# Two graph layers with a nucleus threshold: the last three chunks of logits read by VectorE in step one, a shorter threshold, and three PSUM banks with a new order in step two

## The diff under test

In step one ScalarE copies only the first four chunks. VectorE takes the other three out of PSUM itself, with the maximum of each as a second result. Three products of the sum of exponentials move from ScalarE and VectorE to GpSimd (`prepare`). `threshold` and `narrow` have fewer operations in a row. Step one turns four groups ahead of the sixth group of `spread`, and ScalarE copies the turned groups later. In step two the logits have three banks and the turned blocks three (before two and four), TensorE's and ScalarE's lists have another order, and the row maximum of tile t+1 comes ahead of the second `bisect`.

```diff
+            copied = 4 if first_step else NC
...
-                LB = [banks[0], banks[1]]
-                TB = [banks[2], banks[3], banks[6], banks[7]]
+                LB = [banks[0], banks[1]] if first_step else [banks[0], banks[1], banks[2]]
+                TB = [banks[2], banks[3], banks[6], banks[7]] if first_step else [banks[3], banks[6], banks[7]]
...
 # TensorE, make_logits
-                            if i >= 2:
-                                pe.wait_ge(sem["logits_stored"], i - 1)
+                            if i >= NLB:
+                                earlier, chunk = divmod(i - NLB, NC)
+                                if chunk < copied:
+                                    pe.wait_ge(sem["logits_stored"], earlier * copied + chunk + 1)
+                                else:
+                                    pe.wait_ge(sem["logits_taken"], earlier * (NC - copied) + chunk - copied + 1)
...
 # TensorE, step one: L(0,1) S0 L(2,3) S1 L(4,5,6), then
-    S2 S3 S4 S5 T0 T1 T2 S6 T3 T4 M0 M1 T5 M2 M3 T6 M4 M5 M6
+    S2 S3 S4 T0 T1 T2 T3 S5 T4 T5 M0 T6 M1 M2 S6 M3 M4 M5 M6
 # TensorE, step two (L make_logits, S spread, T turn, M multiply)
-    L(0..6) T0 S0 S1 T1 T2 S2 T3 S3 M0 S4 S5 M1 T4 M2 T5 T6 M3 S6 M4 M5 M6
+    L(0,1) S0 S1 L(2..6) T0 T1 T2 M0 T3 S2 M1 S3 M2 T4 T5 S4 M3 S5 T6 M4 S6 M5 M6
...
 # ScalarE, step one
-                                store_logits(t + 1, range(2, NC))
+                                store_logits(t + 1, range(2, copied))
...
-                            turned(0, 1)
-                                probe(t + 1, 0, amid_first, lambda: turned(5))
+                                probe(t + 1, 0, lambda: turned(0, 1, 2, 3), lambda: turned(4, 5))
                                 probe(t + 1, 1, lambda: turned(6), nothing)
...
 # ScalarE, step two
-                                count_ties(t - 1)
-                                lift(t - 1)
                                 read_sides(t - 1)
+                                count_ties(t - 1)
+                                lift(t - 1)
...
 # GpSimd
+                    def prepare(t):
+                        pool.wait_ge(sem["exp_ready"], t + 1)
+                        chain.did(pool.tensor_scalar(col(t, "floor"), col(t, "sum"), -(1 - P_NUCLEUS + 1e-7), None, ALU.mult))
+                        chain.did(pool.tensor_scalar(col(t, "target"), col(t, "sum"), P_NUCLEUS, None, ALU.mult))
+                        chain.did(pool.tensor_scalar(col(t, "negtarget"), col(t, "sum"), -P_NUCLEUS, None, ALU.mult))
...
+                        pool.tensor_scalar(col(t, "neglimit"), ...).then_inc(sem["prepared"], 1)
...
 # VectorE, row_max
-                        dve.wait_ge(sem["logits_stored"], (t + 1) * NC)
-                        chain.did(dve.tensor_reduce(col(t, "max"), logits[t % 3][:, 0:N], AX.X, ALU.max))
+                        dve.wait_ge(sem["logits_stored"], (t + 1) * copied)
+                        if first_step:
+                            chain.did(dve.tensor_reduce(highest(t, 0), logits[t % 3][:, 0:s.CHUNKS[copied][0]], AX.X, ALU.max))
+                            for n in range(copied, NC):
...
+                                dve.wait_ge(sem["logits_done"], i + 1)
+                                dve.tensor_scalar(logits[t % 3][:, at:at + w], LB[i % NLB][:, 0:w], 1.0, None,
+                                                  ALU.mult, ALU.max, accum_out=highest(t, n - copied + 1)
+                                                  ).then_inc(sem["logits_taken"], 1)
...
 # VectorE, narrow: four links in a row before, two after
...
 # VectorE, threshold
-                        chain.did(dve.tensor_tensor_scan(incl, ones[:, :], v, col(t, "above"), ALU.mult, ALU.add))
-                        chain.wait()
-                        chain.did(dve.tensor_tensor(excl, incl, v, ALU.subtract))
-                        chain.wait()
-                        chain.did(dve.tensor_scalar(pen[:, 1:BEST], excl[:, 1:BEST], col(t, "target"), BIG,
-                                                    ALU.is_ge, ALU.mult))
-                        chain.wait()
-                        chain.did(dve.tensor_tensor(kept, v, pen, ALU.add))
+                        chain.did(dve.tensor_tensor_scan(excl, ones[:, :], before(t), col(t, "negabove"),
+                                                         ALU.mult, ALU.subtract))
+                        chain.wait()
+                        chain.did(dve.scalar_tensor_tensor(kept, excl, col(t, "negtarget"), v, ALU.is_le, ALU.max))
...
 # VectorE, order of step two
                             bisect(t, 0)
                             if previous:
                                 keep(t - 1)
-                            bisect(t, 1)
                             if following:
                                 row_max(t + 1)
-                            for k in range(2, late):
+                            for k in range(1, late):
                                 bisect(t, k)
```

More of the change, by code:

```diff
@@ L799, in step @@
                          "spare", "over_mean", "var", "log_var", "sigma", "shifted", "least", "most", "hop", "rinv",
-                         "part", "part_up"]
+                         "part", "part_up", "negabove", "negtarget", "neglimit"]
                 PAIRS = ["point0", "point1", "up", "top", "bottom", "d_top", "d_bottom", "high", "deep", "width", "point2"]
@@ L822, in best, with before @@
                     return small[t % 3][:, 96 + BEST * n:96 + BEST * (n + 1)]
+                def before(t):
+                    return small[t % 3][:, 95:95 + BEST]
                 def winners(t):
@@ L921, in turn @@
                             pe.wait_ge(sem["kept_ready"], t + 1)
-                        if i >= 4:
-                            pe.wait_ge(sem["turned_stored"], i - 3)
+                        if i >= NTB:
+                            pe.wait_ge(sem["turned_stored"], i - NTB + 1)
                         for b in range(w):
-                            last = pe.transpose(TB[i % 4][:, bass.ts(b, P)], kept[:, bass.ts(g + b, P)], ident[:, :])
+                            last = pe.transpose(TB[i % NTB][:, bass.ts(b, P)], kept[:, bass.ts(g + b, P)], ident[:, :])
                         last.then_inc(sem["turned"], 1)
@@ L961, in _ @@
                             if present:
-                                for n in range(2, 6):
+                                for n in (2, 3, 4):
                                     spread(t, n)
                             if previous:
-                                for n in range(3):
+                                for n in range(4):
                                     turn(t - 1, n)
+                            if present:
+                                spread(t, 5)
+                            if previous:
+                                turn(t - 1, 4)
+                                turn(t - 1, 5)
+                                multiply(t - 1, 0)
+                                turn(t - 1, 6)
+                                multiply(t - 1, 1)
+                                multiply(t - 1, 2)
                             if present:
@@ L969, in _ @@
                             if previous:
[L970 to L978, removed]
+                                for n in range(3, NG):
                                     multiply(t - 1, n)
@@ L981, in _ @@
                             if following:
-                                make_logits(t + 1, range(NC))
-                            if previous:
-                                turn(t - 1, 0)
+                                make_logits(t + 1, (0, 1))
                             if present:
@@ L987, in _ @@
                                 spread(t, 1)
+                            if following:
+                                make_logits(t + 1, (2, 3))
+                                make_logits(t + 1, (4, 5))
+                                make_logits(t + 1, (6,))
                             if previous:
+                                turn(t - 1, 0)
                                 turn(t - 1, 1)
                                 turn(t - 1, 2)
+                                multiply(t - 1, 0)
+                                turn(t - 1, 3)
                             if present:
@@ L1011, in _ @@
                             if previous:
-                                for n in range(4, NG):
-                                    multiply(t - 1, n)
+                                multiply(t - 1, 5)
+                                multiply(t - 1, 6)
                 @block.scalar
@@ L1029, in store_logits @@
                             act.wait_ge(sem["logits_done"], i + 1)
-                            act.activation(logits[t % 3][:, at:at + w], LB[i % 2][:, 0:w], ACT.Copy
+                            act.activation(logits[t % 3][:, at:at + w], LB[i % NLB][:, 0:w], ACT.Copy
                                            ).then_inc(sem["logits_stored"], 1)
@@ L1195, in _ @@
```

(48 more changed lines are left out.)

90 lines of the change are left out of this document (47 added, 43 removed).

## The computation

```python
def _adj_from_feats(Xa, W1, W2, W3):
    logits = (Xa @ W1) @ W2 @ (Xa @ W3).T / TAU
    idx = jnp.argsort(-logits, axis=1)
    vals = jnp.take_along_axis(logits, idx, axis=1)
    csum = jnp.cumsum(jax.nn.softmax(vals, axis=1), axis=1)
    k_i = jnp.sum(csum < P_NUC, axis=1) + 1
    ...
    return jax.nn.softmax(jnp.where(keep, logits, -jnp.inf), axis=1)

for s in range(STEPS):                      # STEPS = 2
    A = _adj_from_feats(Xa, W1, W2, W3)
    Xf = Rf @ Xf
    Xb = Rb @ Xb
    Xa = A @ Xa
    Z = Z + (Xf @ U1[s] + Xb @ U2[s] + Xa @ U3[s])
```

## Baseline

| what | value |
|---|---|
| time, median of 3 runs (range) | 2548.35 us (2547.64 to 2549.64) |
| the profiled execution: own time, span | 2547.09 us, 2545.3 us |
| busy share of the span: TensorE matmul, VectorE, ScalarE, GpSimd | 87%, 82%, 79%, 15% |
| start to start of the exponentials, one tile of step one (732.90 to 768.81 us) | 35.91 us |
| start to start of the search on VectorE, one tile of step two (1828.19 to 1872.84 us) | 44.65 us |
| VectorE passes: `bisect`, row maximum, keep | 3684, 3619, 3684 ns each |
| ScalarE copy of 512 and of 256 logits | 595, 385 ns each |

### Its profile

The page is one execution under the profiler, slowest core; times in us unless marked ns, Lnnn a source line. Parts: engine busy times, 40 slices in busy tenths (PEclk is TensorE's granted clock), DMA queues, the critical chain, the costliest instruction groups (busy, mean ns, idle before and its releaser), DMA issues. The chain is left out here.

```text
span 2545.3 us, 25834 instructions
## 1 busy us (share of the span) xinstructions
PE 2224.6 (87%) x8302; PEld 1423.5 (56%) x8302; DVE 2076.8 (82%) x3829; ACT 2000.3 (79%) x3021; POOL 377.1 (15%) x661
## 2 busy tenths in 40 slices
PE   7588888888888887899759999999999999999846
PEld 4366666666666666444325555555555555555535
DVE  4689888988888888244499999999999999999733
ACT  5799999999999985233688898989898898989413
POOL 2121222112221221000011111111111111111100
PEclk9699999999999998899769999999999999999968
DMA  5234443444434431321102211121222112122141
GB/s 202 59 80 113 116 100 87 106 114 102 96 94 114 113 90 36 99 63 42 56 18 49 51 48 38 49 51 47 49 51 49 40 54 44 47 49 51 22 133 54
DMA packets 77980, 183.18 MB, mean 72 GB/s; under 512 B 11665, under 2 KB 57872, under 8 KB 77840
## 3 DMA queue, kind: packets, MB, share of 16 engines
q1 hardware_dynamic: 56800, 125.48, 15.5%
q0 software_dynamic: 18720, 54.53, 12.6%
q10 hardware_dynamic: 2320, 1.48, 0.2%
HBM read 154.19 MB, written 27.28 MB: 71 GB/s over the span
## 5 line engine op out<-in xcount | busy, mean ns | idle before, releaser
L1392 DVE SCALAR_TENSOR_TENSOR s_junk<-s_logits,s_small,s_expd 128x3327 uint8<-128x3327 f32 x208 | 766.3, 3684 | 4.6
L935 PE MATMUL bank<-h_aug,s_attT 128*128 128x256 f32 x2704 | 625.8, 380 | 28.8 <-ACT s_attT L1161 28.8
L911 PE MATMUL bank<-both,s_adj 128*128 128x512 f32 x1352 | 619.3, 607 | 0.0
L935 PEld LDWEIGHTS bank<-h_aug,s_attT 128*128 128x128 f32 x2704 | 500.9, 190 | 134.8 <-ACT s_attT L1161 41.6
L911 PEld LDWEIGHTS bank<-both,s_adj 128*128 128x128 f32 x1352 | 259.0, 196 | 277.8 <-issue 275.0
L899 PE MATMUL bank<-KTr,QT 64*128 64x512 f32 (+1 forms) x728 | 293.5, 686 | 137.2 <-ACT s_logits L1030 136.3
L911 PE MATMUL bank<-h_aug,s_adj 128*128 128x257 f32 x1352 | 324.1, 391 | 9.4 <-ACT s_spread_out L1168 9.4
L1094 ACT ACTIVATE s_junk<-s_expd,s_small 128x3327 int8<-128x3327 f32 x104 | 319.2, 3069 | 1.8
L1098 ACT ACTIVATE s_junk<-s_expd,s_small 128x3327 int8<-128x3327 f32 x104 | 319.8, 3075 | 1.0
L911 PEld LDWEIGHTS bank<-h_aug,s_adj 128*128 128x128 f32 x1352 | 252.5, 193 | 89.9 <-issue 45.0
L1030 ACT ACTIVATE s_logits<-bank 128x512 f32<-128x512 f32 (+1 forms) x364 | 190.1, 565 | 115.9 <-PE bank L899 115.8
(11 more groups left out here) (215 smaller groups left out, 2250.4 us busy)
## 6 DMA issues: line engine op xcount, KB each, us to landing
s_adj<-adj_turned SPq DMA_DIRECT2D x104, 832.0 KB, 5.3
s_adj_total<-adj_turned POOLq DMA_DIRECT2D x52, 832.0 KB, 10.0
z<-s_sides_out POOLq DMA_DIRECT2D x52, 128.0 KB, 3.3
spread<-s_spread_out SPq DMA_DIRECT2D x26, 128.5 KB, 2.9
m_spread_in<-spread SPq DMA_DIRECT2D x26, 128.5 KB, 2.2
attended<-s_att_out SPq DMA_DIRECT2D x26, 128.0 KB, 1.7
m_att_in<-attended SPq DMA_DIRECT2D x26, 128.0 KB, 2.2
z<-m_z_out SPq DMA_DIRECT2D x26, 128.0 KB, 1.7
```

The lines of the kernel that those rows point to most:

```text
L911: done = pe.matmul(SX[:, 0:width], half(t, h)[:, bass.ts(jj, P)], rows_of(j), start=(j == 0), stop=(j == T - 1))
L935: last = pe.matmul(AB[:, 0:D], attT[i % 4][:, b, :], h_aug[:, g + b, 0:D], start=(g + b == 0), stop=(g + b == T - 1))
L1392: chain.did(dve.scalar_tensor_tensor(junk[:, 0:N], logits[t % 3][:, 0:N], col(t, "cand"), expd[t % NE][:, 0:N], ALU.is_gt, ALU.mult, accum ...
```

## Expected

Three engines are nearly full in both steps, and a loop between ScalarE and VectorE sets the time of a tile. 43 us from step one and 30 us from step two sum to 73 us: 2475 us, range 2452 to 2505.

## Timing with the edit

Run time went down by 3.3%.

| | before | after |
|---|---|---|
| time, median of 4 runs each | 2547.99 us | 2463.91 us |
| ratio, 95% interval | | 0.9668 (0.9653 to 0.9683) |
| span of the profiled execution | 2545.3 us | 2462.6 us |

A forecast was written before the change was run, and what follows sets the result against it.

The forecast's parts named there:

- 43 us from step one: Step one, over 25 rounds: 1.7 us a tile off, from an earlier row maximum and a dropped ScalarE wait.
- 30 us from step two: Step two: VectorE's list gets 1.4 us shorter; counted as 1.2 us a tile, since TensorE has little room.
- Step one, the row maximum: VectorE, step one: maximum starts 2.4 us earlier, takes 1.1 us longer, so the exponentials start 1.3 us earlier.
- Step one, the probes: ScalarE, step one: drops a 0.9 us wait for turned blocks, of which VectorE, nearly as late, leaves about half.
- Step one, TensorE: TensorE, step one: its busy 31.6 us a tile fit into 34.2 us.
- the gap ahead of the search: VectorE, step two: 0.47 us idle at the start of the search goes, as ScalarE finishes its probes long before.
- the end of the threshold: VectorE, step two: the threshold loses 0.4 us a tile.
- the row maximum 0.13 us shorter: VectorE, step two: the maximum loses 0.1 us a tile.
- the start of the search: VectorE, step two: the start gains 0.15 us a tile, counted against the savings.
- the narrowing: VectorE, step two: takes 1.4 us in a row and loses 0.6 us.
- The rival: Fuller TensorE granted 0.86 in step two, work grows to 48 us a tile, about 2595 us; chance of slower 0.03.

## Afterwards

### Why the prediction was right, and where its sizes were off

**The main cause.** The change took 84 us off (2548.0 to 2463.9 us; ratio 0.9668, 0.9653 to 0.9683), and 53.4 us of it lie in step one. There a tile is set by a loop between ScalarE and VectorE (exponentials, probes, search, row maximum), and VectorE stood waiting 3.21 us in it for ScalarE's last copy of logits. As VectorE now takes the last three chunks out of PSUM itself, this wait is 0.72 us in a tile of 33.14 us (before: 35.91), ScalarE's waits in a tile fell from 2.91 to 1.67 us, and its work from 33.0 to 31.5 us. With these copies alone put back on ScalarE the kernel took 2510.7 us, 46.7 us more. The new order of TensorE and ScalarE in step one is the condition: with the old order put back alone the kernel took 2554.7 us, slower than before the change (ratio 1.0031, 1.0018 to 1.0043). There TensorE, behind its new wait for VectorE, does 32 instructions ahead of the first transposes, at a lower clock (8.90 us, before 7.22), and ScalarE waits 4.47 us for those transposes. Measured against the kernel before, step one gains 9.9 us where only the chunks are missing from the change (894.4 to 884.5), loses 36.2 us where only the new order is missing, and gains 53.4 us with the whole change. The products on GpSimd and the shorter chains are part of all three; the chains brought nothing in step one (840.5 us without them, 841.0 with them), and the products were not taken out alone.

**The place and the direction: right.** I forecast 2475 us (2452 to 2505), with 43 us from step one and 30 us from step two. The time came out 11 us below that. Measured were 53 and 21 us, and 8 us from the start, the end and the stretch between the steps, which I had not counted. That the sum came so near is in part luck: step one was 10 us better than I said and step two 9 us worse.

**Step one, the row maximum: right mechanism, too small.** I said that it starts 2.4 us earlier and takes 1.1 us longer, 1.3 us in all. In a tile of 33.14 us it starts 2.55 us earlier relative to the search (5.37 against 7.92 us) and takes 0.69 us longer up to the end of the operation that releases the exponentials (4.49 against 3.80 us), 1.87 us in all. I had given the pass over 2048 columns 2.2 us (2.29) and the three chunks 2.2 us; they take 1.9, from 721.84 to 723.78, with 0.18 us of waiting for the last chunk in it.

**Step one, the probes: mis-sized by half.** Of ScalarE's 0.9 us wait for turned blocks I counted only about half, as VectorE would be nearly as late with its own list. The gain was the whole: from the exponentials to the search 24.15 us became 23.25. VectorE had 0.45 us of idle time at the start of the search, and its threshold became 0.43 us shorter, which together just cover it; I had counted one of the two. Even that second part was not needed: with the long chains put back alone, step one took the same time, as VectorE's wait ahead of the maximum took them up (0.37 us instead of 0.72). A later start of the search costs a tile nothing as long as this wait is left.

**Step one, TensorE: the step that was missing.** I wrote that its 31.6 us a tile fit into 34.2 us. By the windows it was 31.5 (351.01 us of 400), and they do fit (374.02 us of 400 after the change), but I did not price its new wait of 1.87 us for a bank that VectorE has to free. In the round looked at, the granted clock is 0.50 for a while behind it, 24 instructions take 7.16 us in place of 5.48, and a tile takes 33.8 us in place of 33.14: 0.65 us, which works against the first two errors. The instructions behind the wait are as slow or slower in 16 of 25 rounds; in the other nine the same wait costs little or nothing more. That the lower clock causes the difference was read from these two kinds of rounds in one trace, from 8.90 against 7.22 us for 32 instructions where the old order was put back, and from the kernel with the copies back on ScalarE, where the wait for a bank is 0.30 us and the 24 instructions take 5.5 us in every tile; no run removed the wait by itself.

**Step two: right mechanism, 1.02 instead of 1.2 us a tile.** VectorE is the engine that is nearly always busy there, and the change shortens its list. The terms, from one tile of each trace: the gap ahead of the search fell from 0.56 us to 0 (I had 0.47), the end of the threshold became 0.43 us shorter (I had 0.4), the operation that gives the mass above the threshold 0.07 us longer, the row maximum 0.13 us shorter (0.1), the start of the search 0.17 us longer (0.15). The term that missed is the narrowing, the small operations behind the first pass of the search. I gave it 0.6 us. It brought 0.16, since it is 0.46 us shorter and VectorE then waits 0.30 us for GpSimd, which counts the ties. Together they give 1.04 us, and the medians differ by 1.02. I also took a tile of 44.65 us as the usual one; the median is 44.41, and about one tile in five is longer in both kernels. TensorE's time in a tile of 44.65 us is 43.3 us by the windows, and not 43.1; no term of the sum hangs on it. With the order and banks of step two put back alone the kernel took 2475.9 us, with the long chains put back alone 2472.9 us: 7.9 and 6.6 us in the stretch of step two. The rest of its 21.4 us was not taken apart. What both runs left in place are the products on GpSimd (in step two five of them, with the limit made from one) and the earlier release of the exponentials; that they bring it is not shown.

**The rival: not seen.** I had named as the way to a slower kernel that TensorE, fuller, would be granted a clock of 0.86 in step two. It was granted 0.98 there, 0.96 before. A lower clock came in another place: in step one, behind the new wait, where the mean fell from 1.00 to 0.96.

### What to carry to other kernels

Where a loop between two engines sets the time, move work off the engine whose results the other one waits for, even if both are nearly full, and then place what the third engine does around the new wait. An order tuned for the old waits can turn the gain into a loss (here from -84 to +7 us). A shortened chain brings only as much as the next input is early: look who else feeds its next instruction. And price a new wait of TensorE also by the instructions behind it, at the clock that they may get: here the same 1.87 us cost little or nothing more in nine rounds of step one, and 1.7 us more in most of the others.

### What the runs showed of the hardware that was not expected

A small operation of GpSimd can take as long as the pass of VectorE beside it. The timeline of GpSimd, after, step two:

```profile
1801.84 0.21 POOL L1301 TENSOR_SCALAR s_small<-s_small 128x1 f32<-128x1 f32 x1
1803.25 3.31 POOL L1306 TENSOR_SCALAR s_small<-s_small 128x1 f32<-128x1 f32 x1 [1.20 <-ACT s_junk L1156]
...
1824.42 0.21 POOL L1282 TENSOR_SCALAR s_small<-s_small 128x1 f32<-128x1 f32 x1
1824.71 3.46 POOL L1283 TENSOR_SCALAR s_small<-s_small 128x1 f32<-128x1 f32 x1
```

VectorE's passes over logits and exponentials ran from 1802.74 to 1806.43 and from 1824.42 to 1828.11. The two operations on one column that are shown to begin within them ended 0.13 and 0.06 us after them. The whole trace has 780 such operations of GpSimd. Those that take more than 0.6 us are 147, and all of them begin within a VectorE pass that reads logits and exponentials together and end 0.04 to 0.13 us after it; 60 begin within a row maximum, which reads one input, and take 0.2 to 0.34 us, as those between the passes do. The Trainium skill, "SBUF — State Buffer", section "Who interferes with whom", says that a VectorE instruction with two inputs in SBUF contends with a GpSimd instruction that reads SBUF, and calls such contention an exclusive lock; by that rule the 3.31 us are nearly all a wait, and the trace agrees. This is the path by which GpSimd came 0.30 us late for VectorE. ScalarE's wait for the products that were moved to GpSimd stayed small, 1.7 us in the whole execution.

In step two a late TensorE shows in single tiles. In the tile that starts at 1800.18 us it waits 2.61 us for the kept weights, and its clock is 0.50 from 1812 to 1816 us. In the next one it reaches the logits 9.1 us after the start of the search instead of 6.4, VectorE waits 1.08 us for them, and the tile takes 44.56 us instead of 43.39. Here too a wait does not always lower the clock: behind one of 2.51 us at 1420.17 it stayed at 1.00.
